# Shared expert split without VectorE, its left-over rows as one operand, routed tiles weighed one step sooner

### Which function is being tuned?

```python
def _mlp(x, gw, uw, dw):
    return jax.nn.silu(x @ gw.T) * (x @ uw.T) @ dw.T
B, S, _ = hidden_states.shape
x = hidden_states.reshape(B * S, H)
rw = _route(x, gate_w, gate_bias)
expert_out = jax.vmap(lambda gw_, uw_, dw_: _mlp(x, gw_, uw_, dw_))(Wg, Wu, Wd)
routed = jnp.einsum('eth,te->th', expert_out, rw)
shared = _mlp(x, Sg, Su, Sd)
out = (routed + shared).reshape(B, S, H)
```

### Which lines change?

- `REST`: of tile 1, the 48 left-over rows come as one operand: gate rows in columns 0 to 63 and up rows in columns 64 to 127, its down weights in partitions 64 to 127. Its half steps (1 and 13) have one product instead of two. ScalarE writes zeros to the lower half of the silu tile and the silu of gate to the upper half. The first weight transfer is made in four parts, and the splits of that tile skip its middle third.
- The shared tiles are no longer copied by VectorE: ScalarE takes their high part from the product tile, GpSimd the low part over all 512 columns (once rw is there), and their down matmuls are both at step 14.
- Routed tiles are weighed from step 14, with tile 2 first. `keep_x2(1)` comes behind `experts_high(1)`, half step 11 ahead of `logits_of(1)`.
- For the last four tiles, the first two down matmuls wait for the high part alone. The last tile's low part is all VectorE's.

The diff, without its unchanged surroundings:

```diff
 SC = -(-SI // P)
 NC = SC + RC
+REST = SC - 1
 CH = 3 * P
 PC = 2
 NP = NC // PC
@@ -44,14 +45,16 @@
 AFTER = 1
 SPLIT = 12
 NF = 3
-ROUTED = 15
-LATE = 15
+ROUTED = 14
+SHARED, SHARED_DOWN = 2, 14
+LATE = 14
 X2T_AT = 4
 HIGH, LOW, DOWN = 1, 2, 4
 NA = ROUTED + 1
 NT = 5
 TWICE = (3, 9, 10)
 HS = 208
+ENDING = 4
 NH = 5
 LOWS = (3, 1, 1, 6, 1, 4)
 EPS = 1e-5
...
 
-
-            return max(p + AFTER, ROUTED + p * CATCH_UP[0] // CATCH_UP[1])
-
-        STEPS = range(weighed(NC - 1) + DOWN + 1)
+            if p < SC:
+                return SHARED + p
+            return max(p + AFTER, ROUTED + (p - SC) * CATCH_UP[0] // CATCH_UP[1])
+
+        def downed(p):
+
+            return SHARED_DOWN if p < SC else weighed(p) + DOWN
+
+        STEPS = range(downed(NC - 1) + 1)
 
         def due(e, after):
 
@@ -283,7 +299,7 @@
         def splits_at(e):
 
             return [i for i in range(EARLY, NC)
-                    if e == max(i - AHEAD, weighed(i - NW) + DOWN + 1 if i >= NW else 0)]
+                    if e == max(i - AHEAD, downed(i - NW) + 1 if i >= NW else 0)]
 
 
 
...
+            sp.dma_start(w_stage[:, 0, 0:rest + HALF], wall_d[:, 0:rest + HALF]).then_inc(w_in[0], 16)
+            sp.dma_start(w_stage[:, 0, rest + HALF:rest + P], wall_d[:, rest + P:rest + P + HALF]).then_inc(w_in[0], 16)
+            for half in range(2):
+                sp.dma_start(w_stage[P - HALF - HALF * half:P - HALF * half, 0, rest + 2 * P:rest + 3 * P],
+                             wall_d[HALF * half:HALF * half + HALF, rest + 2 * P:rest + 3 * P]).then_inc(w_in[0], 16)
+            for i in range(1, NP):
                 if i >= NSTAGE:
                     sp.wait_ge(wlo_ready, (i - NSTAGE + 1) * PC)
                 sp.dma_start(w_stage[:, i % NSTAGE, :], wall_d[:, i * PW:i * PW + PW]).then_inc(w_in[i % NSTAGE], 16)
...
                 at = w_at(i)
-                pool.tensor_tensor(w_lo[:, at], staged(i), w_hi[:, at].bitcast(F32), ALU.subtract).then_inc(wlo_ready, 1)
+                pool.tensor_tensor(parts(w_lo[:, at], i), parts(staged(i), i), parts(w_hi[:, at].bitcast(F32), i), ALU.subtract).then_inc(wlo_ready, 1)
 
             def rms_factor(u):
                 s, own = u // D, slice(u % D * JT, u % D * JT + JT)
...
             def hidden_low(q):
+                if q == 0:
+                    pool.wait_ge(rw_ready, 1)
                 pool.wait_ge(hhi_ready, q + 1)
                 if q >= NH:
                     pool.wait_ge(down_done, q - NH + 1)
-                pool.tensor_tensor(h_lo[q % NH][:, 0:HS], h_t[q % NT][:, 0:HS], h_hi[q % NH][:, 0:HS].bitcast(F32), ALU.subtract).then_inc(lop_ready, 1)
+                h, own = (a_t[q], slice(0, TB)) if q < SC else (h_t[q % NT], slice(0, HS))
+                pool.tensor_tensor(h_lo[q % NH][:, own], h[:, own], h_hi[q % NH][:, own].bitcast(F32), ALU.subtract).then_inc(lop_ready, 1)
 
             for e in STEPS:
                 for i in splits_at(e):
                     low_part(i)
                 for p in due(e, LOW):
-                    hidden_low(p)
+                    if p < NC - 1:
+                        hidden_low(p)
 
         @block.scalar
         def _(act):
...
             def high_part(i):
-                act.wait_ge(w_in[i // PC % NSTAGE], 16 * (i // PC // NSTAGE) + 16)
+                act.wait_ge(w_in[i // PC % NSTAGE], staged_in(i))
                 if i >= NW:
                     act.wait_ge(down_done, i + 1 - NW)
-                act.activation(w_hi[:, w_at(i)], staged(i), ACT.Copy).then_inc(whi_ready, 1)
+                act.activation(parts(w_hi[:, w_at(i)], i), parts(staged(i), i), ACT.Copy).then_inc(whi_ready, 1)
 
             early = iter(range(EARLY))
 
...
                     act.wait_ge(half_a, i - 1)
-                act.activation(s_t[i % 2][:, 0:L], half_ps[i][:, 0:L], ACT.Silu).then_inc(half_s, 1)
+                gate = half_ps[i][:, 0:L]
+                if i % SPLIT == REST:
+
+                    act.activation(s_t[i % 2][0:HALF, 0:L], gate[0:HALF, :], ACT.Copy, scale=0.0)
+                    act.activation(s_t[i % 2][HALF:P, 0:L], gate[0:HALF, :], ACT.Silu).then_inc(half_s, 1)
+                else:
+                    act.activation(s_t[i % 2][:, 0:L], gate, ACT.Silu).then_inc(half_s, 1)
 
             def score_sigmoid():
 
...
                 if i == 9:
+                    experts_high(1)
                     keep_x2(1)
-                    experts_high(1)
                 if i == 10:
                     score_sigmoid()
 
...
-                    act.wait_ge(h_ready, p + 1)
+                    if p < SC:
+                        act.wait_ge(half_a, SPLIT + p + 1)
+                    else:
+                        act.wait_ge(h_ready, p - SC + 1)
                     if p >= NH:
                         act.wait_ge(down_done, p - NH + 1)
-                    act.activation(h_hi[p % NH][:, :], h_t[p % NT], ACT.Copy).then_inc(hhi_ready, 1)
+                    act.activation(h_hi[p % NH][:, :], a_t[p] if p < SC else h_t[p % NT], ACT.Copy).then_inc(hhi_ready, 1)
                 if e == X2T_AT + 1:
                     act.wait_ge(x2T_ready, 1)
                     act.activation(x2T, x2_ps[:, :], ACT.Copy).then_inc(x2T_copied, 1)
...
                 s = i // SPLIT
-                dve.tensor_tensor(a_t[i % SPLIT][:, s * L:s * L + L], half_ps[i][:, L:2 * L], s_t[i % 2][:, 0:L], ALU.mult).then_inc(half_a, 1)
+                up = half_ps[i][:, 0:L] if i % SPLIT == REST else half_ps[i][:, L:2 * L]
+                dve.tensor_tensor(a_t[i % SPLIT][:, s * L:s * L + L], up, s_t[i % 2][:, 0:L], ALU.mult).then_inc(half_a, 1)
 
             def half_hiddens(a, b):
                 for i in range(a, b):
...
                     dve.wait_ge(s_ready, f + 1)
-                    if e >= NA:
-                        dve.wait_ge(h_ready, e - NA + 1)
+                    if e >= NA + SC:
+                        dve.wait_ge(h_ready, e - NA - SC + 1)
+                    elif e >= NA:
+                        dve.wait_ge(lop_ready, e - NA + 1)
                     tt(a_t[e % NA], up_ps[f % NF][:, :], s_t[f % 2], ALU.mult).then_inc(a_ready, 1)
 
             def late(e):
...
                     dve.wait_ge(down_done, q - NH + 1)
-                tt(h_lo[q % NH][:, HS:TB], h_t[q % NT][:, HS:TB], h_hi[q % NH][:, HS:TB].bitcast(F32), ALU.subtract).then_inc(lov_ready, 1)
+                own = slice(HS if q < NC - 1 else 0, TB)
+                tt(h_lo[q % NH][:, own], h_t[q % NT][:, own], h_hi[q % NH][:, own].bitcast(F32), ALU.subtract).then_inc(lov_ready, 1)
 
             for e in STEPS:
                 f = e - SPLIT
...
                 for p in due(e, LOW):
-                    hidden_low(p)
+                    if p >= SC:
+                        hidden_low(p)
                 for p in due(e, 0):
+                    if p < SC:
+                        continue
                     if p < SPLIT:
                         dve.wait_ge(half_a, SPLIT + p + 1)
                     else:
                         dve.wait_ge(a_ready, p - SPLIT + 1)
-                    if p >= NT:
+                    if p >= NT + SC:
                         dve.wait_ge(lop_ready, p - NT + 1)
-                        dve.wait_ge(lov_ready, p - NT + 1)
-                    if p < SC:
-                        dve.tensor_copy(h_t[p % NT], a_t[p % NA]).then_inc(h_ready, 1)
-                    else:
-                        dve.wait_ge(rwT_ready, 1)
-                        tt(h_t[p % NT], a_t[p % NA], rw_ps[:, :], ALU.mult).then_inc(h_ready, 1)
+                        dve.wait_ge(lov_ready, p - NT - SC + 1)
+                    dve.wait_ge(rwT_ready, 1)
+                    tt(h_t[p % NT], a_t[p % NA], rw_ps[:, :], ALU.mult).then_inc(h_ready, 1)
                 if late(e):
                     hidden(e)
             dve.wait_ge(down_done, NC)
...
                 own = slice(s * L, s * L + L)
-                for kind in range(2):
+                for kind in range(1 if p == REST else 2):
                     ins = three(half_ps[i][:, kind * L:kind * L + L], w_of(kind, p), x3_hi[:, own], x3_lo[:, own], True, True)
                 ins.then_inc(half_ready, 1)
 
...
             experts_input(1)
-            half_step(10)
+            half_steps(10, SPLIT)
             logits_of(1)
-            half_step(11)
 
             for e in STEPS:
                 f = e - SPLIT
@@ -1204,17 +1242,30 @@
                     for t in range(BT):
                         ins = pe.transpose(x2_ps[:, t * P:t * P + P], x2[:, t, :], ident)
                     ins.then_inc(x2T_ready, 1)
-                if e == ROUTED - 2:
+                if e == ROUTED - 1:
 
                     pe.wait_ge(rw_ready, 1)
                     pe.wait_ge(x2T_copied, 1)
                     for t in range(BT):
                         ins = pe.transpose(rw_ps[:, t * P:t * P + P], rw[:, t, :, :].rearrange("p r e -> p (r e)"), ident)
                     ins.then_inc(rwT_ready, 1)
```

(29 more changed lines are left out.)

### Where does the old version spend its time?

How to read it: one execution, slowest core, us unless ns; L and a number is a source line. 1 busy time by engine, 2 the same in 40 slices (tenths; PEclk the granted TensorE clock), 3 DMA queues, 4 the chain that set the end, 5 groups by cost and what they waited for, 6 DMA issues and landing times.

```text
span 140.9 us, 2592 instructions; the slowest of 8 cores (139.1 to 140.9 us)
## 1 busy us (share of the span) xinstructions
PE 133.5 (95%) x715; PEld 109.8 (78%) x715; DVE 118.1 (84%) x275; ACT 96.4 (68%) x201; POOL 95.9 (68%) x139
## 2 busy tenths in 40 slices
PE   5989999999999899899999999999999999999990
PEld 4656777888998799588878888888888888888850
DVE  2673699779668359969999999999999999999962
ACT  0449894286576965577988885977797689766520
POOL 4449465747696870087669999879878978784340
PEclk9999999999999999999999999999999999999999
DMA  4876703400743430006105425233213000000002
GB/s 86 172 224 157 308 15 110 110 3 19 194 126 112 125 103 0 0 10 189 27 0 137 117 88 149 74 112 111 62 58 112 0 0 0 0 2 5 2 2 74
DMA packets 5633, 11.26 MB, mean 80 GB/s; under 512 B 882, under 2 KB 2418, under 8 KB 5618
## 3 DMA queue, kind: packets, MB, share of 16 engines
q1 hardware_dynamic: 4768, 10.04, 25.5%
q10 hardware_dynamic: 850, 1.05, 2.5%
HBM read 10.82 MB, written 0.26 MB: 79 GB/s over the span
## 4 chain that ended last, share of the span: by engine, by line
PE 72%; DVE 13%; issue 4%; POOL 4%; ACT 3%; POOLq 1%; DVEq 0%; ACTq 0%
PE bank L966 17%; PE bank L968 16%; PE bank L967 16%; PE bank L931 4%; PE bank L977 4%; PE bank L978 4%; DVE arena L748 3%; POOL arena L421 2%; DVE arena L916 2%; PE bank L1071 2%; DVE arena L853 1%; POOL h_lo L431 1%; PE bank L1062 1%; PE bank L1007 1%; ACT L556 1%
## 5 line engine op out<-in xcount | busy, mean ns | idle before, releaser
L369 POOL TENSOR_TENSOR w_lo<-w_stage,w_hi 128x384 fp32r<-128x384 f32 x46 | 47.4, 1042 | 23.5 <-ACT w_hi L463 22.5
L966 PE MATMUL bank<-x_hi,w_hi 128*128 128x512 f32 (+1 forms) x116 | 41.3, 356 | 0.7 <-DVE arena L748 0.7
L968 PE MATMUL bank<-x_lo,w_hi 128*128 128x512 f32 (+1 forms) x116 | 40.1, 345 | 0.0
L967 PE MATMUL bank<-x_hi,w_lo 128*128 128x512 f32 (+1 forms) x116 | 40.0, 345 | 0.0
L599 ACT ACTIVATE h_hi<-arena 128x512 fp32r<-128x512 f32 x46 | 28.6, 633 | 13.7 <-DVE arena L916 11.0
L431 POOL TENSOR_TENSOR h_lo<-arena,h_hi 128x208 fp32r<-128x208 f32 x46 | 31.4, 693 | 7.3 <-ACT h_hi L599 7.1
L916 DVE TENSOR_TENSOR arena<-arena,bank 128x512 f32<-128x512 f32 x44 | 28.7, 675 | 0.0
L895 DVE TENSOR_TENSOR h_lo<-arena,h_hi 128x304 fp32r<-128x304 f32 x46 | 28.2, 637 | 0.3 <-ACT h_hi L599 0.3
L966 PEld LDWEIGHTS bank<-x_hi,w_hi 128*128 128x128 f32 x116 | 21.9, 189 | 4.7 <-issue 1.6
L853 DVE TENSOR_TENSOR arena<-bank,arena 128x512 f32<-128x512 f32 x34 | 23.1, 679 | 1.4 <-PE bank L968 1.4
L968 PEld LDWEIGHTS bank<-x_lo,w_hi 128*128 128x128 f32 x116 | 21.9, 189 | 2.7
(11 more groups left out here) (149 smaller groups left out, 163.8 us busy)
## 6 DMA issues: line engine op xcount, KB each, us to landing
w_stage<-in_wall SPq DMA_DIRECT2D x23, 384.0 KB, 3.8
arena<-in_wc SPq DMA_DIRECT2D x2, 192.0 KB, 6.6
arena<-in_wc ACTq DMA_DIRECT2D x1, 384.0 KB, 8.2
arena<-in_wc ACTq DMA_DIRECT2D x1, 256.0 KB, 7.2
arena<-in_x SPq DMA_DIRECT2D x1, 128.0 KB, 3.3
arena<-in_x ACTq DMA_DIRECT2D x1, 128.0 KB, 3.6
arena<-in_wc ACTq DMA_DIRECT2D x1, 128.0 KB, 6.0
arena<-in_mo SPq DMA_DIRECT2D x2, 64.0 KB, 6.0
```

Source lines behind the costliest of these rows:

```text
L369: pool.tensor_tensor(w_lo[:, at], staged(i), w_hi[:, at].bitcast(F32), ALU.subtract).then_inc(wlo_ready, 1)
L966: pe.matmul(o, wk[0], hi, start=first, stop=False)
L967: pe.matmul(o, wk[1], hi, start=False, stop=False)
L968: return pe.matmul(o, wk[0], lo, start=False, stop=final)
```

### What were the times without the change?

| what | before |
|---|---|
| time, median of 3 runs | 142.7 us (142.48 to 142.87) |
| the profiled execution: time, span of its slowest core | 142.68 us, 140.9 us |
| spans of the 8 cores | 139.1 to 140.9 us |
| granted TensorE clock, 8 cores | 0.994 to 1.0 |
| busy, TensorE matmul | 133.5 us (95%) |
| busy, VectorE | 118.1 us (84%) |
| busy, ScalarE | 96.4 us (68%) |
| busy, GpSimd | 95.9 us (68%) |
| chain that ended last, by engine | TensorE 72%, VectorE 13%, issue 4%, GpSimd 4%, ScalarE 3% |

### What was expected?

It took TensorE's issue rate to bound the full-width stretch, so only the part ahead and the tail could shrink: 142.7 - 0.35 - 0.8 = 141.55, said as 141.6 us, range 140.9 to 142.4.

### What happened to the run time?

Faster: a run takes 1.2% less time than it did.

The changed kernel takes 140.88 us (median of 4 runs, 140.65 to 140.97) against 142.61 us of the kernel before on the same chip (142.48 to 142.87): a ratio of 0.9882, 95% interval 0.9863 to 0.9901, or 1.7 us (1.4 to 2.0). 140.88 us lies at the lower edge of the forecast range, 140.9 to 142.4. The profiled execution took 140.97 us, with a span of 139.2 us on its slowest core (137.9 to 139.2 over the cores). The granted clock was 0.999 to 1.000 on the eight cores, 0.994 to 1.0 before.

The account below looks back on a forecast made before the run.

Parts of the forecast that it names:

- Half a product less for the left-over tile: Half step 1, ahead of the full-width matmuls: three fewer matmuls at 0.116 us each end TensorE's chain 0.35 us sooner.
- The same in the second sequence worth nothing: Second sequence's half: the same saving brings nothing, since VectorE's routing sets the pace up to 59.76 us.
- the new order of the logits, the zeroing copy and the wide GpSimd subtractions: Ahead of the tail: ScalarE's sum unchanged by moving keep_x2; zeroing copy and two full-width GpSimd subtractions fit idle time.
- The strongest way to the other side: Routing 0.5 us later, weight splits stalled 0.8 us, tail giving 0.8 back: 143.2 us; slower by over 0.3% given 0.10.
- The tail: Last matmuls of the kernel: 0.8 us gained, from letting two matmuls go early and from VectorE's cleared backlog.
- the bound from TensorE's gaps: Tail: nine more matmuls at 0.22 us from 134.45 end at 136.45 instead of 137.37, so at most 0.9 us.
- the last tiles' split wait: Tail: first two matmuls go at the high half, subtraction all on VectorE (about 0.7): last matmul at 136.6 instead of 137.37.
- the earlier catch-up: Tail: clears VectorE's backlog and gives the rest of the tail's gain, with no separate size.
- earlier weighing and the lighter VectorE bring nothing there by themselves: First to last full-width matmul: TensorE already issues at its fastest and keeps 342 matmuls, so no gain there.
- one window of 10 us near the end: Basis for TensorE's pace in the full-width stretch: 46 matmuls in 10 us at granted clock 1.00.
- the forecast 1.15 us: Whole kernel: 0.35 us from half step 1 and 0.8 us from the tail, taken off 142.7 us.
- TensorE's floor: Full-width stretch: 0.22 us per matmul, from 46 in 10 us, as fast as TensorE ever issues.

### Why was the prediction right in direction, and its sum too small?

**What made the kernel faster.** The main cause is that VectorE is no longer behind when the last tiles come. Routed tiles are weighed sooner, so the stretch in which three tiles are weighed in two steps ends seven steps earlier. From there VectorE gains 0.3 us and more on TensorE with each tile, and it starts the last gate times up as soon as the product is there; it was 1.4 us late before. TensorE's gaps over the last ten matmuls, 0.88 us, are gone. With the old pace put back and all else kept, the stretch from the transposes of rw to the final addition takes 76.9 us instead of 75.5 (76.6 before the change), and the kernel 1.0015 times the time before: the whole gain is lost. The pace is not enough alone. The kernel before with only the new pace took 76.8 us for that stretch: TensorE waited 0.7 us for the first tiles' low halves, and the common wait for high and low halves left 0.5 us of gaps at the end. Neither the early weighing nor the shared tiles' new path, which empties VectorE, gained anything there without the other. With VectorE's part of the shared tiles put back as idle work in the changed kernel it took 76.0, since TensorE lost 0.5 us at a product buffer: by this run about half of the 1.1 us hangs on VectorE's spared time, and the rest is kept by the new path and the pace.

**Half a product less for the left-over tile: right.** The prediction had TensorE's queue on the chain in the first sequence's half step of that tile, and 0.35 us for its three matmuls. The distance from the input's transposes to the scan's last y matmuls went from 26.9 to 26.5 us, and with three matmuls put back in their place it was 26.9 again.

**The same in the second sequence worth nothing: right.** From the last unit's squares to the transposes of rw both kernels take 21.1 us. TensorE only waits longer there for VectorE's half products, 1.4 us instead of 0.7.

**No harm by the new order of the logits, the zeroing copy and the wide GpSimd subtractions: right.** The strongest way to the other side was sigmoid and routing 0.5 us late and 0.8 us of stalled weight splits. The unchanged 21.1 us exclude the first; from the transposes of rw on TensorE has no gap, which excludes the second.

**The tail: right in size, wrong in its parts.** The prediction took 0.8 us, with 0.9 as the bound from TensorE's gaps; it measured 0.88. The bound made the size right, not the shares: the prediction gave nearly 0.8 of it to the last tiles' split wait (their first two down matmuls go as soon as the high half is there), and the rest to the earlier catch-up. The runs turn this around. With the common wait put back the stretch behind rw takes 75.9 us instead of 75.5, so the split wait is worth 0.4 us. With the old pace the low halves come 1.0 us apart, for tiles whose matmuls need 0.68, and the split wait is worth 0.5 us (76.9 against 77.4).

**The step that failed** is "earlier weighing and the lighter VectorE bring nothing there by themselves", said of the stretch between the first full-width matmul and the last. It rested on one window of 10 us near the end, with 46 matmuls. The stretch had a gap of 0.18 us near 73 us, behind GpSimd's low part of weight tile 21, whose slot is freed by the down matmuls of tile 0; with those in step 14 instead of 19 it is gone, also when the old pace is put back. So the forecast 1.15 us stands against 1.5 us between the fixed points (0.4 + 0.2 + 0.9) and 1.7 us of the medians; that interval, 1.4 to 2.0 us, holds both but not the forecast. What the 0.2 us between the two are stays open. And the lighter VectorE, priced at nothing, is worth 0.5 us once the pace is the early one, by the run that put its load back (3.1 us of it, where 2.5 were taken away). The prediction also left out that the shared tiles' down matmuls, moved ahead, delay the products of tiles 15 to 19 by 1.4 us; with the old pace VectorE waited 2.0 us more there than in the kernel before.

TensorE's floor was read 3% short, as 0.22 us from 46 matmuls in 10 us, a count that takes in those that only reach into the window; the error in the tail's bound is 0.06 us. In the changed kernel seven matmuls of 512 columns start from 134.00 to 135.36, 0.227 us apart, at a granted clock of 1.00 (2.4 GHz). The Trainium skill, page "TensorE: Matmul & The Clock Gate", section "Step-by-step: what each phase is for", has about 216 ns for the gap of back-to-back matmuls of 512 columns. The trace is 5% above.

The Trainium skill's page "Perfetto Trace Analysis", section "Optimization Strategies", advises that where the matmul engine idles for others, those on the critical path be made faster. The runs agree, with a bound: 3.1 us more of VectorE's work in steps 15 to 18 cost 0.5 us and not 3.1, because only one gap came of it.

### What carries over to other kernels?

Where two engines run at nearly the same pace, follow the distance between them tile by tile instead of their busy shares: a backlog that costs nothing for 60 us is paid for in the last tiles, when the leading engine has no other work to hide it. Here, taking work from the follower helped only when later work was moved into the room: left idle, the room was lost again at the end. When work of the leading engine is moved ahead too, ask what the follower does while it waits for the product behind it. For a tail, the sum of the leading engine's gaps over its last instructions was a sound bound, but look for gaps in the whole stretch and not in one window.

### What was not expected of the hardware?

Busy shares hid what mattered. From 110 to 120 us TensorE and VectorE (the second and the fourth figure behind the window) were each busy for 10.00 us in the kernel before, in the changed one and in the changed one with the old pace:

```profile
110.00:120.00 10.00, 10.00 (x46) 8.28 (x45) 10.00 (x18) 7.89 (x16) 8.59 (x12) 1.00 0.00 0
```

```profile
110.00:120.00 10.00, 10.00 (x46) 8.28 (x45) 10.00 (x19) 7.54 (x15) 9.03 (x12) 1.00 0.00 0
```

```profile
110.00:120.00 10.00, 10.00 (x46) 8.29 (x45) 10.00 (x18) 7.85 (x17) 8.60 (x13) 1.00 0.00 0
```

Yet VectorE was 1.7 to 3.0 us behind there (tiles 35 to 38) in the changed kernel and 3.6 to 4.9 us with the old pace. VectorE's instructions of 0.68 us start 0.60 us apart (128.03 and 128.63 in the kernel before), so no break shows between them, and an engine that works off a backlog looks as full as one that builds it up.

A stopped TensorE pays more than the wait. After each gap in the kernel before, the next distance was 0.30 to 0.34 us instead of 0.227 (73.34 to 73.68 and 136.81 to 137.14), at a granted clock of 1.00: about 0.1 us per stop, which closing the gap gives back too.

VectorE's own subtractions change in length with what GpSimd does. Those of 304 columns with both operands in the arena took 0.46 us in the kernel before where no GpSimd instruction was under way, and up to 0.99 us where one was; 29.3 us for all 46, where 0.46 each would be 21.2. The longest in the changed kernel with the old pace (69.15 to 70.38 us) began 0.12 us behind a GpSimd subtraction (69.03 to 70.05) and ended 0.33 us behind its end. VectorE's multiplications that read a bank took 0.67 to 0.69 us throughout. So moving work to GpSimd can cost VectorE time again, and this stands in no busy share either.
